# The reload of VO moved from the end of the context stage into the attention stage

## The edit

SyncE's waits for the stores and its loads of VO move from the end of the context stage to the beginning of SyncE's part of the attention stage. SyncE's wait for the loads' landing goes; in its place TensorE waits for them at the first output of each turn of four blocks. The tile from which VO is stored was one of the context stage's own; it now lives as long as both stages, as the stores may still be reading it, and so does the semaphore of the stores.

```diff
 # stage_context
-        vo = sb("vo", [S2, NB, H, D])
+        vo = mem["vo_heads"]
-        limits_done, stored, ld_vo = sem("limits_done"), sem("stored"), sem("ld_vo")
+        limits_done, stored = sem("limits_done"), mem["vo_stored"]
         @block.sync
         def _(sp):
             for b in range(NB):
                 emptied(sp, J_VO + (b + 1) * H // 2 - 1)
                 emptied(sp, J_VO + (b + 1) * H // 2 - 2)
                 sp.dma_start(mem["vo_dram"][b, :, :].rearrange("(h j) e -> j h e", j=S2), vo[:, b, :, :]).then_inc(stored, 16)
-            sp.wait_ge(stored, 16 * NB)
-            for b in range(NB):
-
-                vo_b, vo_to = mem["vo_dram"][b], mem["vo"][:, b]
-                sp.dma_start(vo_to[:, 0:HJ_CHUNKS - 1, :], vo_b[0:(HJ_CHUNKS - 1) * P, :].rearrange("(c p) e -> p c e", p=P)).then_inc(ld_vo, 16)
-                sp.dma_start(vo_to[0:HJ_LAST, HJ_CHUNKS - 1, :], vo_b[(HJ_CHUNKS - 1) * P:HJ, :]).then_inc(ld_vo, 16)
-
-                sp.dma_start(vo_to[HJ_LAST:HJ_LAST + 1, HJ_CHUNKS - 1, :], io["L0_xattn_bo"].unsqueeze(0)).then_inc(ld_vo, 16)
-            sp.wait_ge(ld_vo, 16 * 3 * NB)
 # stage_attention
+        ld_vo = sem("ld_vo")
         @block.sync
         def _(sp):
 
+            sp.wait_ge(mem["vo_stored"], 16 * NB)
+            for b in range(NB):
+
+                vo_b, vo_to = mem["vo_dram"][b], mem["vo"][:, b]
+                sp.dma_start(vo_to[:, 0:HJ_CHUNKS - 1, :], vo_b[0:(HJ_CHUNKS - 1) * P, :].rearrange("(c p) e -> p c e", p=P)).then_inc(ld_vo, 16)
+                sp.dma_start(vo_to[0:HJ_LAST, HJ_CHUNKS - 1, :], vo_b[(HJ_CHUNKS - 1) * P:HJ, :]).then_inc(ld_vo, 16)
+
+                sp.dma_start(vo_to[HJ_LAST:HJ_LAST + 1, HJ_CHUNKS - 1, :], io["L0_xattn_bo"].unsqueeze(0)).then_inc(ld_vo, 16)
             sp.dma_start(mem["w_r"][:], io["L0_ffn_Wr"].rearrange("(k p) e -> p k e", p=P)).then_inc(ld_experts, 16)
...
             def outputs(turn, s):
                 n = turn * TURN + s
                 pe.wait_ge(added, n + 1)
+                if s == 0:
+                    pe.wait_ge(ld_vo, 16 * 3 * NB)
                 for c in range(HJ_CHUNKS):
 # build
+        mem["vo_stored"] = ctx.enter_context(nc.semaphore("vo_stored"))
...
-        stage_context(nc, io, mem)
-        stage_attention(nc, io, mem)
+        with ExitStack() as folded:
+            mem["vo_heads"] = folded.enter_context(nc.sbuf_tensor("vo_heads", [S2, NB, H, D], F32))
+            stage_context(nc, io, mem)
+            stage_attention(nc, io, mem)
         stage_experts(nc, io, mem)
```

## The computation

```python
def _L0_xattn_ref(x, context, mask, Wq, Wkv, Wo, bo):
    q = x @ Wq
    kv = context @ Wkv
    k, v = jnp.split(kv, 2, axis=-1)
    q, k, v = (heads(q), heads(k), heads(v))          # 16 heads of 64
    sim = jnp.einsum('bhid,bhjd->bhij', q, k) * SCALE
    sim = jnp.where(mask[:, None, None, :], sim, max_neg)
    sim = jnp.clip(sim, -5.0, 5.0)
    attn = jax.nn.softmax(sim, axis=-1)
    out = jnp.einsum('bhij,bhjd->bhid', attn, v)
    out = out.transpose(0, 2, 1, 3).reshape(x.shape[0], x.shape[1], INNER)
    return out @ Wo + bo

x = _layernorm(x + mixer(x))
x = _layernorm(x + _L0_xattn_ref(x, ctx_1024, mask, ...))
x = _layernorm(x + experts(x))
```

## The kernel as it stood

| | before |
|---|---|
| median of 3 runs | 1877.05 us (1873.87 to 1883.76) |
| the profiled execution's own time | 1875.16 us |
| its span in the profile | 1873.3 us |
| TensorE (PE) busy | 1517.1 us, 81% |
| VectorE (DVE) busy | 1582.7 us, 84% |
| ScalarE (ACT) busy | 1453.7 us, 78% |
| GpSimd (POOL) busy | 1357.8 us, 72% |
| stores of VO (vo_dram<-vo) | 2 of 1232 KB |
| main loads of VO (vo_in<-vo_dram) | 2 of 1152 KB |

### Its profile

How to read it: one execution, slowest core, us unless ns; L and a number is a source line. 1 busy time by engine, 2 the same in 40 slices (tenths; PEclk the granted TensorE clock), 3 DMA queues, 4 the chain that set the end, 5 groups by cost and what they waited for, 6 DMA issues and landing times. The chain is left out here.

```text
span 1873.3 us, 31368 instructions
## 1 busy us (share of the span) xinstructions
PE 1517.1 (81%) x10436; PEld 1256.8 (67%) x10436; DVE 1582.7 (84%) x1540; ACT 1453.7 (78%) x2638; POOL 1357.8 (72%) x617
## 2 busy tenths in 40 slices
PE   7977777777778888777888877788887869998897
PEld 3434777777677777766777777777777756777584
DVE  6676999999999999989999999999999535554357
ACT  3656999999989999989999999999999023232242
POOL 0144999999889999978999998999999102220633
PEclk9977999999999999989999999999999889997999
DMA  3002333323322333332233332233333346000464
GB/s 120 10 6 105 113 111 104 112 103 112 121 94 104 111 112 111 106 120 89 105 113 112 107 125 95 102 113 106 108 112 113 135 123 202 0 1 1 155 192 138
DMA packets 84001, 192.87 MB, mean 103 GB/s; under 512 B 9043, under 2 KB 46127, under 8 KB 83647
## 3 DMA queue, kind: packets, MB, share of 16 engines
q1 hardware_dynamic: 80831, 183.13, 28.4%
q0 software_dynamic: 3072, 8.39, 1.5%
HBM read 165.90 MB, written 25.59 MB: 102 GB/s over the span
## 5 line engine op out<-in xcount | busy, mean ns | idle before, releaser
L883 POOL TENSOR_TENSOR prod<-x,C_all 128x1024 f32<-128x1024 f32 x512 | 1218.3, 2395 | 72.8 <-DVE x L798 50.0
L798 DVE TENSOR_TENSOR_SCAN x<-decay,inp 128x1024 f32<-128x1024 f32 x512 | 1149.5, 2270 | 15.1 <-ACT decay L686 5.3
L703 PE MATMUL inp<-ident,inT 128*128 128x128 f32 x4096 | 558.6, 280 | 260.1 <-DVE x L798 129.5
L680 ACT ACTIVATE inT<-duT,B_now 128x256 f32<-128x256 f32 x1792 | 740.4, 495 | 16.5 <-PE inp L703 16.5
L703 PEld LDWEIGHTS inp<-ident,inT 128*128 128x128 f32 x4096 | 450.9, 143 | 353.8 <-ACT inT L680 160.5
L686 ACT ACTIVATE decay<-delta,rates_now 128x1024 f32<-128x1024 f32 x512 | 557.8, 1137 | 10.9 <-DVE x L798 10.9
L711 PE MATMUL yT<-ident,prod 128*128 128x128 f32 x4096 | 538.4, 275 | 2.5 <-POOL prod L883 2.5
L711 PEld LDWEIGHTS yT<-ident,prod 128*128 128x128 f32 x4096 | 469.9, 143 | 5.6 <-POOL prod L883 3.4
L1055 POOL TENSOR_TENSOR p<-p,den 128x1232 f32<-128x1232 f32 x16 | 36.0, 2249 | 119.4 <-DVE den L1019 119.4
L791 DVE TENSOR_SCALAR inT<-duT,B_now 128x256 f32<-128x256 f32 x256 | 116.4, 455 | 0.2 <-PE inp L703 0.2
L479 POOL TENSOR_TENSOR delta<-pos,delta 128x1024 f32<-128x1024 f32 x8 | 18.8, 2353 | 126.0 <-DVE delta L547 126.0
(11 more groups left out here) (181 smaller groups left out, 1180.5 us busy)
## 6 DMA issues: line engine op xcount, KB each, us to landing
C_all<-C_dram SPq DMA_DIRECT2D x256, 512.0 KB, 3.6
xs_dram<-zero SPq DMA_DIRECT2D x2, 2944.0 KB, 17.0
eo_dram<-eo SPq DMA_DIRECT2D x46, 128.0 KB, 2.0
xs<-xs_dram SPq DMA_DIRECT2D x22, 256.0 KB, 3.1
sz_dram<-sz SPq DMA_DIRECT2D x8, 512.0 KB, 2.6
sz_q<-sz_dram SPq DMA_DIRECT2D x4, 1024.0 KB, 6.6
vo_dram<-vo SPq DMA_DIRECT2D x2, 1232.0 KB
vo_in<-vo_dram SPq DMA_DIRECT2D x2, 1152.0 KB
```

Of the source, the lines that this page charges most:

```text
L680: last = nc.scalar.activation(inT[n % N_T][:, c, :], chunks(quarter)[:, c, :], ACT.Identity, scale=B_now[s][:, c, col:col + 1])
L703: last = nc.tensor.transpose(inp[i % N_IN][:, c * P:(c + 1) * P], inT[n % N_T][:, c, k * P:(k + 1) * P], mem["ident"][:])
L798: nc.vector.tensor_tensor_scan(state[i % N_STATE][:], decay[i % N_DECAY][:], inp[i % N_IN][:], 0.0, ALU.mult, ALU.add).then_inc(scan_done, 1)
L883: nc.gpsimd.tensor_tensor(prod[i % N_PROD][:], state[i % N_STATE][:], C_all[n % N_C][:], ALU.mult).then_inc(prod_done, 1)
```

## Timing with the edit

New time over old: 0.9925, so faster.

| | before | after |
|---|---|---|
| median of 6 runs each | 1877.02 us (1873.07 to 1885.61) | 1863.28 us (1861.42 to 1870.88) |
| ratio, 95% interval | | 0.9925 [0.9895, 0.9954] |
| the profiled execution's own time | 1875.16 us | 1870.88 us |
| its span in the profile | 1873.3 us | 1869.0 us |

The kernel became 13.7 us faster by the medians; the interval of the ratio allows 8.6 to 19.7 us. The profiled execution after is the slowest of its six, and context, which lies behind the mixer, begins 9.1 us later in it than in the profile before. So the two traces are compared by distances inside the part that changed, and not by absolute times.

A forecast was written before the change was run, and what follows sets the result against it. The prediction took SyncE's wait for VO's stores and loads to hold the context stage open while nothing computes. 1877.05 - 11.6 (wait) - 1 (clock) = 1864.5 us, between 1860 and 1871.

The forecast's parts named there:

- The size of the removed wait: End of context: closing wait for VO's stores and loads leaves; attention begins near 1526.4 instead of 1538.0, 11.6 us earlier.
- That VO would be there at the first output: Attention's first output, about 1549 once moved: VO's loads land at about 1538, so TensorE should not wait.
- The reserve: Attention: VO's loads land some 11 us ahead of the first output that needs them.
- The clock: TensorE at attention's beginning: a gap of two or three us may keep the clock high, giving 1 us or so.
- the added wait in each turn: Attention's turns: one satisfied wait added in each, costing under 0.1 us.
- That the gain would reach the end: Stages behind are chains starting when attention ends, so all of 11.6 and 1 us should reach the end.
- The way to the other side: Attention's beginning: wait also hid something needed, half the gain or more lost, scan longer: 1880 us; slower given 0.04.

The follow-up runs named there:

- second profile of the changed kernel: The changed kernel run again with nothing changed, to get another profile; measured 1862.58 us.

## Review

### Why the forecast held, and the steps that missed

The forecast was 1864.5 us, 12.6 less than before, and 1863.28 was measured. That the two agree within 1.2 us is in part luck: the interval of the gain is 8.6 to 19.7 us, and the gain up to attention's first output was 13.7 us in one profile of the changed kernel and 11.0 in another.

The main cause of the 13.7 us is the wait that closed the context stage, which now runs beside attention's beginning. In the kernel before, TensorE stood idle for 13.44 us while SyncE waited for VO's stores and loads; in the changed kernel the gap is 1.96 us, and context's first wide matmul to attention's first transposes is 11.5 us shorter (39.06 to 27.54). With the changed kernel's loads, tiles and semaphores kept and only TensorE's wait put at attention's start, the gap was 12.8 us, ended by VO's landing, and the time was that of the kernel before, ratio 1.0011 [0.999, 1.0033]. So the loads' new place gives nothing by itself, and the gain comes only once TensorE no longer waits for them at attention's start. Whether moving that wait alone, with the loads issued in context as before, would give all of it was not tested; by an estimate from the trace before it would not, since the issuing alone ends 5.2 us behind the stage's last arithmetic.

Point by point:

- The size of the removed wait was read from the trace as 11.6 us, from the last reciprocal at 1526.2 to the stage's end at 1538.0. TensorE's gap shrank by 11.5 us in both profiles of the changed kernel. The step is sound because no engine computed anything in that stretch.
- That VO would be there at the first output, so that nothing is given back, held: no idle time stands before it. The reserve was forecast as 11 us and is 8.8 (landing at 1547.4, first output at 1556.17): this step missed by 2.2 us, since the first output itself came 2.2 us sooner after attention's first transposes, a speed-up that the forecast had at 1 us and left out of the reserve. In the second profile of the changed kernel, where that way was 21.13 us, the small load issued behind VO landed at 1541.6 and the first output came at 1551.85, a reserve of 10.2 us. With 3.5 MB more loaded ahead of VO, the landing moved by about 10.3 us, TensorE stood idle for 1.8 us before its first output, and the way there grew by 1.9 us. So the gain holds only while the loads are done within some 19.6 us of the first transposes.
- The small load issued behind VO took 6.1 us to land instead of 1.6. The Trainium skill's page "DMA: Bandwidth & Descriptors", section "Queues, rings and completion order", says that each DMA engine takes the descriptors of a ring in order and that a semaphore's increment lands only after the engine's earlier writes; the traces agree. Where TensorE waited for VO itself, at attention's start, it was released at 1538.63, and the small load landed at 1538.8; with that agreement it serves here as a marker for VO's landing.
- The clock was estimated to give back another 1 us. It gave 2.2 us in one execution of the changed kernel and 0.6 in another (21.77 us to the first output before, 19.61 and 21.13 after). The mechanism was shown apart from the change: with matmuls added inside the old wait and all transfers left where they were, the clock behind it was 1.00 instead of 0.50 and the way to the first output 19.60 us. The Trainium skill's page "TensorE: Matmul & The Clock Gate", section "Loop structure matters more than you think", says that a loop which leaves TensorE idle in a wait for a DMA drops its clock to the lower level; the trace agrees, with 0.68 over the 13.44 us gap and 0.50 in the scores behind it. So the mechanism was right, and the size was that of neither execution: behind the same gap of 1.96 us the clock once stayed at 1.00 and once fell.
- That the added wait in each turn would cost under 0.1 us held: from the first output to attention's last instruction it is 144.7 us before and after.
- That the gain would reach the end held: from the first output to the end it is 312.6 us before and 312.8 and 308.9 after. No loss shows, and as attention's part is the same, the difference of the two profiles lies in the experts' stage.
- The way to the other side, that attention's beginning needs something the wait was hiding, did not occur: attention's first instruction came 0.3 us after context's last, and the first transposes 0.9 us after that, as they did before (1538.01 to 1538.95).

The two profiled spans alone, 1873.3 and 1869.0 us, would have told of a gain of 4.3 us. Context, behind the mixer that the change does not touch, began 9.1 us later in that execution, and in another profile of the same changed kernel 7 us earlier again.

### What to carry to other kernels

Where a stage ends in a round trip through memory, look for a stretch in which every compute engine shows zero busy time: here its whole length was to be had, as the next stage's first use of the data lay later than the landing. Moving the loads gave nothing while the consumer still waited at the stage's start, so move the consumer's wait to the first use. The reserve is the time from the next stage's start to that use, less the landing, and a faster start makes it smaller. In a long kernel with a noisy part ahead, compare distances between fixed instructions around the change, since the spans of two single executions can hide two thirds of the gain.

### What the runs showed of the hardware

- A TensorE gap of 1.96 us left the granted clock at 1.00 (2.4 GHz) in two executions, one of the changed kernel and one with more loads ahead of VO, and was followed by stretches with a mean of 0.63 and 0.57 in a third, of the changed kernel (0.50 is the low level, 1.2 GHz), with the same instructions on both sides. The long gaps, 13.44 and 12.79 us, were each followed by 0.50.
- The rate of the transfers beside the matmuls did not go with the clock: it was 1.00 with TensorE busy and 175 GB/s moving, 1.00 at 307 GB/s in the changed kernel's scores, and 0.50 behind the long gaps at 45 GB/s as at 263.
- 17 fp32 matmuls of 128 x 512 stand as 34 rows in the trace and took 0.87 us each at full clock. The duration that the view gives for one such row, 592 ns (median), is neither the cost of a row (0.44 us) nor that of a matmul: rows overlap, so a run of matmuls is sized by its length.
- VO's two batches, 2.52 MB with their last rows, took 10.5 us from the first issue to the landing; 3.54 MB more in front of them added 10.3 us by the small load behind them, about 340 GB/s.
